# Where a kernel of causal attention places its running-maximum scores, by kind of block

## The diff under test

`score_places` no longer gives a front and an inside list but names a place for each score of a block: a (ahead of the next block's first logits), m (between its two logits), e (after both), v (between values and sums), f and g (inside the projection, after its third or fourth and its sixth step).

- Blocks with a projection of K, Q or O: two scores stand at a and f (before: a and e), three at a, e, f (as before), four at a, e, f, g (before: a, m, e and inside).
- Blocks with a projection of V: as before.
- Blocks without a projection: two at a and e (as before), three at a, e, v (before: a, m, e), four at a, m, e, v.

By the numbers of scores and the list FILL, 38 of the 160 blocks move a score from e to f, 4 blocks (chunk 0, Q) take the places a, e, f, g, and 6 blocks take a, e, v. ScalarE's `follow` takes at most one slice pass where it stood, and the rest further on: before the copy of f in a block with a projection, and at the end of other blocks' work. VectorE takes the maxima in the new order and spreads its quantization pieces over all the scores. The arithmetic is the same.

```diff
@@ -115,9 +115,13 @@
 def score_places(blk):
 
     sc = scores_of(blk)
-    inside = sc[-1:] if len(sc) > 2 and blk in FILL else []
-    front = sc[:len(sc) - len(inside)]
-    return front, inside
+    if blk in FILL and FILL[blk][0] != "V":
+        slots = {0: "", 2: "af", 3: "aef", 4: "aefg"}[len(sc)]
+    elif blk in FILL:
+        slots = {0: "", 2: "ae", 3: "aef", 4: "amef"}[len(sc)]
+    else:
+        slots = {0: "", 2: "ae", 3: "aev", 4: "amev"}[len(sc)]
+    return dict(zip(slots, sc))
 
 
 def sc_tile(c, s):
...
@@ -278,13 +282,13 @@
 
 XUSE = [("N", 0), ("N", 1)] + [("S", p, s) for p in range(2) for s in range(4)] + [("M", 0)]
 for _blk, (_pair, _b) in enumerate(BLOCKS):
-    _front, _inside = score_places(_blk)
-    XUSE += [("S", q, s) for q, s in _front]
+    _at = score_places(_blk)
+    XUSE += [("S", *_at[k]) for k in "amev" if k in _at]
     if _b == 0 and _pair + 1 < PAIRS:
         XUSE.append(("M", _pair + 1))
     if _blk in LN_STEP and LN_STEP[_blk][1] == 4:
         XUSE.append(("N", LN_STEP[_blk][0]))
-    XUSE += [("S", q, s) for q, s in _inside]
+    XUSE += [("S", *_at[k]) for k in "fg" if k in _at]
 XUSE.append(("N", LN_NO["A", 3]))
 X_NO = {u: i for i, u in enumerate(XUSE)}
 SC = [u[1:] for u in XUSE if u[0] == "S"]
@@ -721,7 +725,7 @@
             pe.wait_ge(rm_v, SC_NO[pair, n_steps(pair // NP) - 1] + 1)
             pe.transpose(X_p[:, 0, 0:128], mx[pair % 2], ident).then_inc(x_pe, 1)
 
-        def project(g, bank, inside):
+        def project(g, bank, at):
             kind, c, o = g
             if kind == "V":
                 pe.wait_ge(wv_in, 16)
@@ -730,9 +734,8 @@
                                     start=(i == 0), stop=(i == 7))
                     if i == 7:
                         ins.then_inc(pj_pe, 1)
-                    if i == 3:
-                        for pair, s in inside:
-                            score(pair, s)
+                    if i == 3 and "f" in at:
+                        score(*at["f"])
                 return
             w = w_tile(g)
             src = QA[c % 2] if kind == "O" else XB[c % 2]
...
@@ -828,23 +832,27 @@
         logits(1)
         for B in range(NBLK):
             pair, b = BLOCKS[B]
-            front, inside = score_places(B)
-            if front:
-                score(*front[0])
+            at = score_places(B)
+            if "a" in at:
+                score(*at["a"])
             if B + 1 < NBLK:
                 logits(2 * B + 2)
-            for x in front[1:-1]:
-                score(*x)
+            if "m" in at:
+                score(*at["m"])
             if B + 1 < NBLK:
                 logits(2 * B + 3)
-            if len(front) > 1:
-                score(*front[-1])
+            if "e" in at:
+                score(*at["e"])
             if b == 0:
                 pe.wait_ge(vv_g, PJ_V["V", pair // NP, 3])
             values(B)
-            if b == 0 and pair + 1 < PAIRS:
+            if "v" in at:
+                score(*at["v"])
+            elif b == 0 and pair + 1 < PAIRS:
                 max_rows(pair + 1)
             sums(B)
+            if "v" in at and b == 0 and pair + 1 < PAIRS:
+                max_rows(pair + 1)
             if B in LN_STEP and LN_STEP[B][1] == 4:
                 ln_stats(LN_STEP[B][0])
             if B in FILL:
...
@@ -1024,10 +1032,10 @@
 
         tk = [0, 0, 0]
 
-        def follow(n):
+        def follow(n, most=99):
 
             tk[0] += n
-            while True:
+            for _ in range(most):
                 if tk[2] < NA and 6 * tk[2] - 5 <= min(tk[0], 6 * tk[1] + 2):
                     absolutes(tk[2])
                     tk[2] += 1
@@ -1067,21 +1075,22 @@
         follow(sum(EARLY_PIECES) - tk[0])
         for B in range(NBLK):
             pair, b = BLOCKS[B]
-            front, inside = score_places(B)
-            if front:
-                score_copy(*front[0])
+            at = score_places(B)
+            if "a" in at:
+                score_copy(*at["a"])
             if B + 1 < NBLK:
                 exp(2 * B + 2)
             if B - 1 in FILL and FILL[B - 1][0] == "O":
                 store_s(FILL[B - 1])
-            for x in front[1:-1]:
-                score_copy(*x)
+            if "m" in at:
+                score_copy(*at["m"])
             if B + 1 < NBLK:
                 exp(2 * B + 3)
-            if len(front) > 1:
-                score_copy(*front[-1])
-            if B > 0:
-                follow(PIECES[B - 1])
+            if "e" in at:
+                score_copy(*at["e"])
+            follow(PIECES[B - 1] if B > 0 else 0, 1)
+            if "v" in at:
+                score_copy(*at["v"])
             if b == 0 and pair + 1 < PAIRS:
                 max_copy(pair + 1)
             if b == n_blocks(pair // NP) - 1:
@@ -1104,8 +1113,14 @@
                 if k >= 10 and LN[L][0] == "A":
                     for i in range(4 * (k - 10), 4 * (k - 10) + 4):
                         gain(LN[L][1], i)
-            for x in inside:
-                score_copy(*x)
+            if B not in FILL:
+                follow(0)
+            if "f" in at:
+                score_copy(*at["f"])
+            if B in FILL:
+                follow(0)
+            if "g" in at:
+                score_copy(*at["g"])
             if B in FILL:
                 evict(FILL[B])
         for i in range(4):
@@ -1395,19 +1410,25 @@
         max_cols(0)
         for B in range(NBLK):
             pair, b = BLOCKS[B]
-            front, inside = score_places(B)
-            n, m = PIECES[B], len(front) + 1
+            at = score_places(B)
+            front = [at[k] for k in "ame" if k in at]
+            later = [at[k] for k in "vfg" if k in at]
+            n, m = PIECES[B], len(front) + len(later) + 1
             for i, x in enumerate(front):
                 row_max(*x)
                 pieces(spread(n, m, i))
+            if "v" in at:
+                row_max(*later.pop(0))
+                pieces(spread(n, m, len(front)))
             if b == 0 and pair + 1 < PAIRS:
                 max_cols(pair + 1)
             if b == 0 and pair > 0:
                 normalize(pair - 1)
             if B in LN_STEP:
                 ln_piece(*LN_STEP[B])
-            for x in inside:
+            for i, x in enumerate(later):
                 row_max(*x)
+                pieces(spread(n, m, m - 1 - len(later) + i))
             pieces(spread(n, m, m - 1))
             if B == LAST_PIECE + 2:
                 added(NA - 1)
```

More of the change, by code:

```diff
@@ L172, in place_pieces @@
         cols = [512 - k_tile(c, 2 * b + e)[1] for e in range(2)]
-        front, inside = score_places(blk)
-        pe = sum(cols) / 512 * 1.95 + max(cols) / 512 * 0.9 + 0.27 * len(front + inside) + 0.4
+        here = scores_of(blk)
+        pe = sum(cols) / 512 * 1.95 + max(cols) / 512 * 0.9 + 0.27 * len(here) + 0.4
         ve = 0.0
-        for q, st in front + inside:
+        for q, st in here:
             ve += max_us(q // NP, st)
@@ L192, in place_pieces @@
             ac += sum(0.2 + (512 - k_tile(nxt[0] // NP, 2 * nxt[1] + e)[1]) / 640 for e in range(2))
-        ac += sum(0.2 + width(q // NP, st) / 640 for q, st in front + inside)
+        ac += sum(0.2 + width(q // NP, st) / 640 for q, st in here)
         ac += 1.3 if b == n_blocks(c) - 1 else 0.0
@@ L744, in project @@
                     ins.then_inc(pj_pe, 1)
-                if i == 3:
-                    for pair, s in inside:
-                        score(pair, s)
+                if i == (2 if "g" in at else 3) and "f" in at:
+                    score(*at["f"])
+                if i == 5 and "g" in at:
+                    score(*at["g"])
         def logits(g):
@@ L817, in pe_prog @@
                 evicted(FIRST[n - 4])
-            project(g, pj_bank(g), [])
+            project(g, pj_bank(g), {})
             if n >= 8:
@@ L856, in pe_prog @@
                 pe.wait_ge(e_a, min(2 * B + 4, 2 * NBLK))
-                project(g, pj_bank(g), inside)
+                project(g, pj_bank(g), at)
         gi = di = 0
@@ L871, in pe_prog @@
                                 pe.wait_ge(pj_a, PJ_NO["O", 3, o - 2] + 1)
-                            project(("O", 3, o), o_bank(o), [])
+                            project(("O", 3, o), o_bank(o), {})
                     pe.wait_ge(g_in[gi % 2], 32 * (gi // 2 + 1))
```

## The computation

```python
xn = layernorm(x)
# attention: 16 query heads, 4 key/value heads, head size 64, causal
q, k, v = xn @ Wq + bq, xn @ Wk + bk, xn @ Wv + bv
s = layernorm(softmax(causal(q / 8 @ k.T)) @ v) * ln_g + ln_b
s = s @ Wo + bo
# FFN, 1024 -> 2816 -> 1024; fp4 rounds blocks of 16 to a grid of 8 magnitudes
f = fp4(silu(fp4(xn) @ fp4(w_gate).T) * (fp4(xn) @ fp4(w_up).T)) @ fp4(w_down).T
out = x + s * silu(f)
```

## Baseline

| | before |
|---|---|
| time, median of 3 runs | 3385.61 us |
| lowest and highest run | 3304.62 and 3432.65 us |
| the profiled execution, its own time | 3304.57 us |
| its span on the slowest core | 3302.7 us |
| spans of the eight cores | 3296.8 to 3302.7 us, granted clock 0.994 to 0.996 |
| PE busy | 3205.2 us (97%) |
| DVE busy | 1791.7 us (54%) |
| ACT busy | 1010.5 us (31%) |
| POOL busy | 154.6 us (5%) |
| chain that ended last | PE 91%, ACT 3%, issue 2%, DVE 2%, DMA 1% |

### Profiler output for the unedited kernel

One profiled execution on the slowest core, in us unless ns is written; L12 is line 12 of the kernel. 1 busy time (PEld: TensorE's weight loads), 2 busy tenths in 40 slices (PEclk: granted clock), 3 DMA queues, 4 the chain that ended last, 5 costly groups with the idle time before them and its releaser, 6 DMA issues.

```text
span 3302.7 us, 38201 instructions; the slowest of 8 cores (3296.8 to 3302.7 us)
## 1 busy us (share of the span) xinstructions
PE 3205.2 (97%) x12172; PEld 1357.2 (41%) x12172; DVE 1791.7 (54%) x3140; ACT 1010.5 (31%) x1329; POOL 154.6 (5%) x269
## 2 busy tenths in 40 slices
PE   7899999999989999999999999999999999999999
PEld 3343333333333333344444444444444444444444
DVE  5676777767776774155366666556666300435000
ACT  2344644665556775422111111111111000111000
POOL 0010100010000000000010001000000000000000
PEclk9999999999999999999999999999999999999999
DMA  5322032101321001114343234541222322223332
GB/s 166 101 73 71 27 105 94 58 26 52 109 77 58 25 32 53 61 60 145 108 147 130 78 120 143 186 137 60 77 79 91 119 97 78 78 69 112 127 115 88
DMA packets 84642, 299.75 MB, mean 91 GB/s; under 512 B 10080, under 2 KB 10464, under 8 KB 79712
## 3 DMA queue, kind: packets, MB, share of 16 engines
q1 hardware_dynamic: 58336, 215.53, 19.5%
q10 hardware_dynamic: 17152, 50.34, 5.0%
q0 software_dynamic: 8960, 31.46, 2.7%
HBM read 241.71 MB, written 55.57 MB: 90 GB/s over the span
## 4 chain that ended last, share of the span: by engine, by line
PE 91%; ACT 3%; issue 2%; DVE 2%; DMA 1%; ACTq 0%; DVEq 0%; SPq 0%
PE ps L882 37%; PE ps L896 18%; PE ps L742 15%; PE ps L785 7%; PE ps L762 6%; PE ps L806 3%; PE ps L713 2%; ACT mem L974 2%; PE ps L766 1%; PE ps L729 1%; ACT mem L1023 0%; DMA mem<-wu 0%; ACT mem L936 0%; DMA wgq<-mem 0%; DMA mem<-wq 0%
## 5 line engine op out<-in xcount | busy, mean ns | idle before, releaser
L882 PE MATMUL ps<-mem 128*128 128x512 f32 x2816 | 1209.5, 592 | 0.0
L882 PEld LDWEIGHTS ps<-mem 128*128 128x128 f32 x2816 | 535.0, 190 | 673.9 <-issue 673.9
L896 PE MATMUL ps<-mem 128*128 128x512 f32 x1408 | 604.8, 592 | 0.0
L742 PE MATMUL ps<-mem 128*128 128x512 f32 x1152 | 518.9, 603 | 12.5 <-DVE mem L1312 10.9
L1013 ACT ACTIVATE mem<-mem 128x1024 bf16<-128x1024 f32 (+2 forms) x156 | 139.7, 896 | 1004.7 <-DVE mem L1185 1004.7
L896 PEld LDWEIGHTS ps<-mem 128*128 128x128 f32 x1408 | 267.5, 190 | 336.7 <-issue 336.7
L742 PEld LDWEIGHTS ps<-mem 128*128 128x128 f32 x1152 | 214.1, 191 | 299.8 <-issue 298.5
L974 ACT ACTIVATE mem<-ps 128x1024 bf16<-128x1024 f32 (+2 forms) x320 | 287.6, 899 | 100.7 <-PE ps L713 89.5
L1453 DVE TENSOR_TENSOR mem<-mem,ps 128x512 f32<-128x512 f32 x88 | 60.6, 688 | 472.0 <-PE ps L882 440.7
L762 PE MATMUL ps<-mem 64*128 64x512 f32 (+3 forms) x1280 | 297.6, 542 | 7.1 <-ACT mem L952 1.8
L1023 ACT ACTIVATE mem<-ps 128x1024 f32<-128x1024 f32 (+1 forms) x320 | 278.3, 902 | 45.8 <-PE ps L766 40.0
(11 more groups left out here) (97 smaller groups left out, 1877.1 us busy)
## 6 DMA issues: line engine op xcount, KB each, us to landing
mem<-wgq SPq DMA_DIRECT2D x88, 512.0 KB, 3.7
mem<-wuq SPq DMA_DIRECT2D x88, 512.0 KB, 4.6
mem<-wdq SPq DMA_DIRECT2D x32, 1408.0 KB, 7.6
mem<-wq ACTq DMA_DIRECT2D x32, 512.0 KB, 3.6
mem<-wo ACTq DMA_DIRECT2D x32, 512.0 KB, 3.8
mem<-wg SPq DMA_DIRECT2D x18, 512.0 KB, 3.7
mem<-wu SPq DMA_DIRECT2D x18, 512.0 KB, 3.7
wgq<-mem SPq DMA_DIRECT2D x18, 512.0 KB, 2.8
```

What stands on the lines that cost most here:

```text
L742: ins = pe.matmul(bank, w[:, i, :], src[:, i, :], start=(i == 0), stop=(i == 7))
L882: ins = pe.matmul(S_p[gi % 2][:, w, :], GW[gi % 2][:, w, i, :], XB[c % 2][:, i, :], start=(i == 0), stop=(i == 7))
L896: ins = pe.matmul(o_bank(di), DW[di % 2][:, i, :], hq[G_IX[c] % 2][:, i, :], start=(i == 0), stop=(i == NHC - 1))
```

## Expected

TensorE bounds the kernel, waiting mainly for score copies. Moved scores save 16 to 20 us, single slice passes perhaps 5, later copies cost 5: 18 us off, median 3368 us (3287 us from the profiled execution), range 3272 to 3405 us.

## Timing with the edit

Change in run time: +1.1%.

| | before | after |
|---|---|---|
| median of 6 runs | 3357.78 us | 3349.19 us |
| lowest run | 3304.62 us | 3346.46 us |
| ratio, after to before, with its 95% interval | | 1.0107 [1.006, 1.0153] |
| profiled execution: spans of the eight cores | 3296.8 to 3302.7 us | 3322.8 to 3347.3 us |
| core 7: wait of ScalarE for gate and up weights | 37.2 us | 72.1 us |

The ratio is taken over the runs of both kernels in which the granted clock was not disturbed on a whole die; the two medians are not to be compared, since half of the runs of before were disturbed. The change makes the kernel about 1% slower, not half a per cent faster, and within the 2% that the forecast allowed either way.

The account below looks back on a forecast made before the run.

Parts of the forecast that it names:

- What bounds the attention: TensorE in the attention waits mainly for ScalarE's copy of the previous score: 52.2 us in 65 cases, 0.8 us each.
- Where they fall away: At the second scores of 38 blocks, some 20 to 25 of the 65 waits would go, 16 to 20 us.
- The room in a projection: Projection matmuls run 3.70 us; the score's 1.02 us copy fits under them, ScalarE having waited 3.16 us for it.
- all later copies and evictions: Later score copies on ScalarE would push some evictions and first scores of the next block, a loss of 5 us.
- The change removes no work.: In 38 blocks the second score only moves from behind the logits into the projection; no work is saved.
- The way to the other side: Slice passes just ahead of a score's copy add 0.8 us waits in some 40 blocks: 14 us slower, 3400 us.
- slice passes one at a time: Taking ScalarE's slice passes singly should shorten a few waits away from the moved scores, perhaps 5 us.

## Afterwards

### Why the prediction was wrong

The prediction was half a per cent faster, 18 us off; the kernel got slower, by 20 to 32 us on cores without the stretch of lowered clock, 26 us by the median of four cores. The measured median, 3349.19 us, lies inside the range of 3272 to 3405 us, but the direction is wrong, and that the number fits is luck: the sum starts from 3385.61 us, the median of three runs of the kernel before that spread over 128 us, the lowest at 3304.62 us. Point by point:

- **What bounds the attention.** It said that TensorE stands still mainly for the copy of the previous score, 52.2 us in 65 waits. That is so, and part of the short waits fell away: on core 7 idle time fell by 16.3 us in the blocks where it fell.
- **Where they fall away.** It gave the 38 moved scores their share of the 65 waits, 20 to 25 cases and 16 to 20 us. This term was too large from the start: 38 of the 144 blocks with two or more scores make 17 of 65 waits, and in the trace of the kernel before only nine waits, 11.7 us together, stood at the second scores of these blocks. In those blocks and the ones behind them 5.7 us of idle time went. The other 10.6 us went elsewhere, where it had hoped for 5: 7.4 us of them in blocks with three or four scores. But the five blocks behind those that now have their third score between values and sums gained 5.9 us.
- **The room in a projection.** This step failed. It took from one row, where ScalarE had idled for 3.16 us ahead of the copy, that a copy inside a projection is always free. But ScalarE also stands in front of weight loads, at block 73 for 5.1 us before and 7.5 us after, and a whole projection of 7.1 us had been swallowing that. With a score in its middle the single score buffer X_p is wanted 3.7 us sooner: at block 73 TensorE waited 4.45 us where it hadn't waited before, and three blocks at such projections gained 10.1 us of idle time. Three more, without a moved score, gained 8.0 us. The prediction priced all later copies and evictions at 5 us.
- **"The change removes no work."** This step failed too, by what it leaves out: the change adds time on TensorE. A score of 64-row tiles costs 0.52 us in a projection of 128-row tiles and 0.22 us behind the logits: 10.8 us over the 38 moves, a term that the sum did not have. Busy time grew by 14.5 us in all, since matmuls also ran at a lower clock behind the long waits (1.7 us at block 73).
- **The way to the other side.** It blamed the slice passes of ScalarE (absolute values and squares of the weights) that are left for later, just ahead of the copy of the score in the projection. The code has them behind that copy; the account of the change ahead of the prediction has this the wrong way round. That the passes are taken one at a time is no cause: with all of them put back where they were, and the moves kept, cores 4 to 7 took 3342.5 to 3349.1 us, against 3322.8 to 3333.2 us after. But a pass ahead of a copy does hurt at one place that the forecast didn't name. In blocks without a projection and with three scores a pass now stands ahead of the copy of the third, and at block 86, behind one of them, it stood in front of a load: TensorE waited 5.33 us, its longest wait for a score's copy.

**The main cause** of the loss is the move of the second score, in 38 blocks, from behind the logits into the projection. With these moves undone alone the kernel took as long as before (ratio 1.001, interval 0.9982 to 1.0037; cores 4 to 7 at 3297.5 to 3304.9 us); with them alone added to the kernel before it took 3325.2 to 3329.9 us against 3304.5 to 3309.9 us, and its attention ended 21.1 us later. The moves cost in two ways: 10.8 us of busy time on TensorE for the places themselves, and long waits for the single score buffer while ScalarE stands in front of a load, with a lower clock behind them. Busy time is the larger part: with the moves alone it grew by 14.1 us on core 7 and idle time by 7.0 us.

The loads themselves also come later. ScalarE's wait for gate and up weights went from 37.2 to 72.1 us on core 7. VectorE now does more of its quantization pieces behind the maximum of a score that arrives mid-projection, the unit's buffer is free later, its load is issued later. With the pieces put ahead of that maximum the wait was 45.9 us and the cores took 3307.6 to 3312.6 us, which gives back 17 of the 26 us. The attention then ended 7.8 to 13.4 us later than before on cores 4 to 7, all of it busy time, as idle time was in sum 0.5 to 6.1 us under that of before. With ScalarE's absolute values started two pieces later, its wait for the loads went but VectorE's for ScalarE rose from 7.7 to 65.3 us, and the time to 3337.6 to 3342.9 us. How each long wait splits between the buffer wanted sooner and the load issued later stays open: no run held one fixed while the other changed.

What came out right: with the moves kept, slice passes one at a time are worth 17 us, where the forecast hoped for 5. The new places of blocks with three or four scores show no gain: with the 38 moves undone idle time fell by 7.5 to 7.9 us in these blocks, it rose by 5.2 to 6.3 us in the five blocks behind those with their third score between values and sums, and on cores 4 to 7 the attention ended from 2.8 us earlier to 8.3 us later than on the same core before.

### What to carry to other kernels

A stage that hides a wait has room only while nothing in it asks for the same buffer. Before putting a producer into the middle of a long stretch of matmuls, look for the longest wait of the engine that empties the buffer, not for its usual idle time, and at what stands ahead of the emptying copy in its program. Compare traces on the same core: between the cores of the kernel before the end of the attention alone differs by 5.8 us (1422.5 to 1428.3 us), as much as a small gain. In this kernel a small matmul of another tile shape and type was cheapest beside matmuls of its own kind (0.22 us, against 0.52 us among others): count the changes that a new order adds, and price them from the sequence around one, not from the row of the matmul. When a row of the profile shows slack once, ask for its worst case too.

### What the runs showed of the hardware

- Two bf16 matmuls on 64-row tiles, 0.39 us on their own row, lengthened a sequence of 128-row fp32 matmuls by 0.52 us, the median of 25 places. Between matmuls of 32-column tiles (values and sums) they cost 0.24 us more than beside the logits.
- A wait of 4.45 us on TensorE was followed by a granted clock of 0.50 for 3 us (from 835 to 838 us on core 7 after), and half a projection took 5.40 rather than 3.70 us.
- On cores 4 and 5 of the kernel after the granted clock was 0.81 over 150 us while cores 6 and 7 of the same die kept 0.97 and more, and cores of the mean clock that goes with it (0.983 to 0.987) came and went from run to run, in both kernels, some 20 to 25 us longer than the others. The Trainium skill, TensorE: Matmul & The Clock Gate, Part 1, tells of a limiter that takes a die to 13/16 of the clock. Here the level agrees (0.81), the extent doesn't: a pair of cores had it, not the die.
